# Edge indices of a graph layer: from two small loads a chunk to one load of long rows, turned by TensorE

**Profile.** How to read it: one execution, slowest core, us unless ns; L and a number is a source line. 1 busy time by engine, 2 the same in 40 slices (tenths; PEclk the granted TensorE clock), 3 DMA queues, 4 the chain that set the end, 5 groups by cost and what they waited for, 6 DMA issues and landing times.

```text
span 998.1 us, 17779 instructions
## 1 busy us (share of the span) xinstructions
PE 743.6 (75%) x4358; PEld 687.2 (69%) x4359; DVE 342.3 (34%) x1007; ACT 249.5 (25%) x604; POOL 738.6 (74%) x789
## 2 busy tenths in 40 slices
PE   0378779687787786978787968778778778768794
PEld 0267668676687776867776867768777768667684
DVE  0136533333333333333333333333333333333333
ACT  0344313121222121322121312122212122212131
POOL 5777777777777777777777777777777777777772
PEclk9989975766757667566667576675766565776756
DMA  7235443333333333334333333333334333333321
GB/s 221 60 76 120 115 97 84 90 87 87 83 90 84 90 83 91 81 93 85 89 85 89 86 88 84 90 82 92 83 91 84 90 84 91 82 92 82 71 47 30
DMA packets 90199, 88.04 MB, mean 88 GB/s; under 512 B 64914, under 2 KB 64914, under 8 KB 90052
## 3 DMA queue, kind: packets, MB, share of 16 engines
q0 software_dynamic: 25024, 38.45, 19.1%
q1 hardware_dynamic: 42288, 39.22, 14.6%
q10 hardware_dynamic: 22868, 10.15, 4.1%
HBM read 84.13 MB, written 3.61 MB: 88 GB/s over the span
## 4 chain that ended last, share of the span: by engine, by line
POOL 66%; issue 23%; DMA 3%; PE 3%; ACTq 1%; ACT 1%; POOLq 1%; DVE 1%; DVEq 0%; SPq 0%
POOL x_src L264 66%; DMA x_rest<-in_x 2%; PE ep L628 1%; ACT sums_t L313 1%; PE win L636 1%; ACTq L291 0%; ACTq L294 0%; POOLq L278 0%; PE tp L601 0%; PE tp L620 0%; DMA x_src<-in_x,src_idx 0%; ACT attr_t L321 0%; ACTq L295 0%; POOLq L275 0%; DMA src_idx<-in_src 0%
## 5 line engine op out<-in xcount | busy, mean ns | idle before, releaser
L264 POOL DMA_INDIRECT x_src<-in_x,src_idx x782 | 737.9, 944 | 243.3 <-issue 237.7
L628 PE MATMUL ep<-w_edge_t,attr_t 97*128 97x96 f32 x1564 | 324.0, 392 | 24.1 <-ACT attr_t L321 23.9
L628 PEld LDWEIGHTS ep<-w_edge_t,attr_t 97*128 97x128 f32 x1564 | 302.3, 297 | 53.9 <-ACT attr_t L321 53.6
L463 DVE TENSOR_TENSOR msg<-ep,x_src 128x384 f32<-128x384 f32 x196 | 100.8, 551 | 513.0 <-DMA x_src<-in_x,src_idx 426.8
L636 PE MATMUL win<-onehot,msg 128*96 128x96 f32 x1564 | 235.8, 334 | 2.4 <-DVE onehot L476 2.4
L636 PEld LDWEIGHTS win<-onehot,msg 128*96 128x96 f32 x1564 | 228.3, 248 | 2.6 <-ACT msg L330 2.6
L343 ACT ACTIVATE std<-mean_var,ln_eps 96x1 f32<-96x1 f32 x98 | 28.9, 295 | 671.1 <-DVE mean_var L508 657.6
L644 PE MATMUL hid<-sums_t,w_t 96*96 x196 | 48.0, 335 | 177.2 <-DVE sums_t L483 177.2
L644 PEld LDWEIGHTS hid<-sums_t,w_t 96*96 96x96 f32 x196 | 29.5, 198 | 196.7 <-issue 196.7
L620 PE MATMUL tp<-ident,attr 128*96 128x128 f32 (+1 forms) x782 | 139.8, 339 | 2.4 <-issue 2.4
L620 PEld LDWEIGHTS tp<-ident,attr 128*96 128x96 f32 (+1 forms) x782 | 113.9, 159 | 5.0 <-issue 2.5
(11 more groups left out here) (49 smaller groups left out, 83.4 us busy)
## 6 DMA issues: line engine op xcount, KB each, us to landing
attr<-in_edge_attr SPq DMA_DIRECT2D x97, 384.0 KB, 3.3
x_src<-in_x,src_idx POOLq DMA_INDIRECT x782
x_win<-in_x ACTq DMA_DIRECT2D x98, 36.0 KB
out<-y ACTq DMA_DIRECT2D x98, 36.0 KB
x_rows<-in_x ACTq DMA_DIRECT2D x1, 2304.0 KB
src_idx<-in_src SPq DMA_DIRECT2D x97, 4.0 KB
dst_idx<-in_dst SPq DMA_DIRECT2D x97, 4.0 KB, 1.8
dst_rows<-in_dst ACTq DMA_DIRECT2D x1, 388.0 KB
```

The lines of the kernel that those rows point to most:

```text
L264: nc.gpsimd.indirect_dma_start(out=x_src[s][0:pc, k, :], out_offset=None, in_=x, in_offset=bass.IndirectOffsetOnAxis(ap=src_idx[s][0:pc, k ...
L463: nc.vector.tensor_tensor(msg[s % 2][0:pc, k0:k1, :], ep[h][0:pc, 0:(k1 - k0) * F].rearrange("p (k f) -> p k f", f=F), x_src[s][0:pc, k0:k ...
L628: last = nc.tensor.matmul(ep[h][0:pc, j * F:j * F + F], attr_t[h][:, j * P:j * P + pc], w_edge_t[:], start=True, stop=True)
```

**Starting point.**

| | before |
|---|---|
| time of a run | 1001.45 us (1001.2 to 1001.7) |
| the profiled execution, its span | 998.1 us |
| TensorE (PE) busy | 743.6 us, 75% |
| GpSimd (POOL) busy | 738.6 us, 74% |
| VectorE (DVE) busy | 342.3 us, 34% |
| ScalarE (ACT) busy | 249.5 us, 25% |
| DMA | 88.04 MB in 90199 packets, mean 88 GB/s; 64914 packets under 512 B |
| chain that ended last | POOL 66%, issue 23%, DMA 3%, PE 3% |
| indirect gathers | 782, one for 128 rows |
| loads of `src_idx` and `dst_idx` | 98 each, 4.0 KB |
| load of `dst_rows` | 388.0 KB of whole chunks and 4.0 KB |

**Reference program.**

```python
ea = edge_attr @ W_edge.T + b_edge              # 100000 x 96
msg = relu(x[src] + ea)                         # a gather of 100000 rows of x
aggr = segment_sum(msg, dst, num_segments=6250)
h = relu(((1.0 + eps) * x + aggr) @ W1.T + b1)
out = layernorm(x + h @ W2.T + b2)              # over the 96 features, no scale or shift
```

**Modification.** All of `src` is loaded once by SyncE as `src_rows` (98 partitions, one for a chunk, of 1024 indices), ahead of the first `attr`. VectorE makes it float, TensorE turns it in eight transposes, and VectorE writes it as integers into `src_all` (128 x 784), from which every gather takes its column. `dst_rows` goes the same way with ScalarE in VectorE's place, into `dst_all`, and one subtraction on VectorE makes `rel_all` from it. The loads of `src_idx` and `dst_idx`, VectorE's subtraction in each chunk and two of SyncE's three waits ahead of a load are gone. GpSimd's program is straight code in place of a loop. There are eight slots in place of six, and the last chunk has 84 partitions with 8 edges each, so 8 gathers in place of 6. The last row of `dst_rows` and `src_rows` comes in two parts, 672 edges and 352 that repeat the end.

```diff
 P = 128
+Q = 128
 K = 8
 HALF = 4
 W = 96
-SLOTS = 6
+SLOTS = 8
 LN_EPS = 1e-5
...
-    CHUNK = P * K
+    CHUNK = Q * K
     FULL = E // CHUNK
     REST = E - FULL * CHUNK
-    KL = 6
-    PL = REST // KL
+    PL = REST // K
     CHUNKS = FULL + 1
     ROUNDS = FULL // SLOTS
-    assert PL * KL == REST and PL <= P and PL % 16 == 0 and CHUNKS <= P
+    BODY = Q - Q % 16
+    HEIGHTS = (PL,) * K
+    assert PL * K == REST and 0 < PL <= min(HEIGHTS) and max(HEIGHTS) <= Q and CHUNKS <= P
+    IDX_GROUP = 4
     NB = -(-N // W)
...
     def shape_of(t):
-        return (PL, KL) if isinstance(t, int) and t == CHUNKS - 1 else (P, K)
+        return (PL, K) if isinstance(t, int) and t == CHUNKS - 1 else (Q, K)
...
-        src_idx = [sb(f"src_idx{s}", [P, K], I32) for s in range(SLOTS)]
-        dst_idx = [sb(f"dst_idx{s}", [P, K], I32) for s in range(SLOTS)]
+        src_rows = sb("src_rows", [CHUNKS, CHUNK], I32)
+        src_rows_f = sb("src_rows_f", [CHUNKS, CHUNK])
+        dst_rows_f = sb("dst_rows_f", [CHUNKS, CHUNK])
+        src_all = sb("src_all", [P, CHUNKS * K], I32)
+        dst_all = sb("dst_all", [P, CHUNKS * K])
+        rel_all = sb("rel_all", [P, CHUNKS * K])
         attr = [sb(f"attr{s}", [P, K, F]) for s in range(SLOTS)]
         x_src = [sb(f"x_src{s}", [P, K, F]) for s in range(SLOTS)]
         attr_t = [sb(f"attr_t{h}", [F + 1, HALF * P]) for h in range(2)]
         msg = [sb(f"msg{m}", [P, K, F]) for m in range(2)]
-        dst_f = sb("dst_f", [P, K])
         dst_rel = sb("dst_rel", [P, K])
...
-            def load(start, s, pc, kc):
-                n = pc * kc
-                sp.dma_start(src_idx[s][0:pc, 0:kc],
-                             src[bass.ds(start, n)].rearrange("(p k) -> p k", k=kc)).then_inc(src_loaded[s], 16)
-                sp.dma_start(dst_idx[s][0:pc, 0:kc],
-                             dst[bass.ds(start, n)].rearrange("(p k) -> p k", k=kc)).then_inc(dst_loaded[s], 16)
-                sp.dma_start(attr[s][0:pc, 0:kc, :],
-                             edge_attr[bass.ds(start, n), :].rearrange("(p k) f -> p k f", k=kc)
+            sp.dma_start(src_rows[0:FULL, :], src[0:FULL * CHUNK].rearrange("(t e) -> t e", e=CHUNK)
+                         ).then_inc(src_loaded, 16)
+            sp.dma_start(src_rows[FULL:CHUNKS, 0:REST], src[FULL * CHUNK:E].rearrange("(t e) -> t e", e=REST)
+                         ).then_inc(src_loaded, 16)
+            sp.dma_start(src_rows[FULL:CHUNKS, REST:CHUNK], src[E - FILL:E].rearrange("(t e) -> t e", e=FILL)
+                         ).then_inc(src_loaded, 16)
+            def load(start, s, pc):
+                body = min(pc, BODY)
+                sp.dma_start(attr[s][0:body, :, :],
+                             edge_attr[bass.ds(start, body * K), :].rearrange("(p k) f -> p k f", k=K)
                              ).then_inc(attr_loaded[s], 16)
+                if pc > body:
+                    sp.dma_start(attr[s][body:pc, :, :],
+                                 edge_attr[bass.ds(start + body * K, (pc - body) * K), :
+                                           ].rearrange("(p k) f -> p k f", k=K)
+                                 ).then_inc(attr_loaded[s], 16)
             for s in range(SLOTS):
-                load(s * CHUNK, s, P, K)
+                load(s * CHUNK, s, Q)
             with sp.Fori(1, ROUNDS) as i:
                 for s in range(SLOTS):
                     start = sp.snap(i * (SLOTS * CHUNK) + s * CHUNK)
-                    sp.wait_ge(gathered[s], i * (16 * K))
-                    sp.sem_inc(sp_steps, 1)
                     sp.wait_ge(turned, i * (2 * SLOTS) + (2 * (s - SLOTS) + 2))
                     sp.sem_inc(sp_steps, 1)
-                    sp.wait_ge(dst_taken, i * SLOTS + (s - SLOTS + 1))
-                    sp.sem_inc(sp_steps, 1)
-                    load(start, s, P, K)
+                    load(start, s, Q)
             for t in range(ROUNDS * SLOTS, CHUNKS):
                 s, u = t % SLOTS, t - SLOTS
-                sp.wait_ge(gathered[s], 16 * K * (t // SLOTS))
                 sp.wait_ge(turned, 2 * u + 2)
-                sp.wait_ge(dst_taken, u + 1)
-                load(t * CHUNK, s, *shape_of(t))
+                load(t * CHUNK, s, shape_of(t)[0])
...
-            def gather(s, pc, kc):
-                for k in range(kc):
+            pool.wait_ge(src_ready, K // IDX_GROUP)
+            for t in range(CHUNKS):
+                s = t % SLOTS
+                if t >= SLOTS:
+                    pool.wait_ge(added, 2 * (t - SLOTS) + 2)
+                for k in range(K):
+                    pc = HEIGHTS[k] if t == CHUNKS - 1 else Q
                     nc.gpsimd.indirect_dma_start(
                         out=x_src[s][0:pc, k, :], out_offset=None, in_=x,
-                        in_offset=bass.IndirectOffsetOnAxis(ap=src_idx[s][0:pc, k:k + 1], axis=0),
+                        in_offset=bass.IndirectOffsetOnAxis(ap=src_all[0:pc, t * K + k:t * K + k + 1], axis=0),
                     ).then_inc(gathered[s], 16)
-            for s in range(SLOTS):
-                pool.wait_ge(src_loaded[s], 16)
-                gather(s, P, K)
-            with pool.Fori(1, ROUNDS) as i:
-                for s in range(SLOTS):
-                    pool.wait_ge(added, i * (2 * SLOTS) + (2 * (s - SLOTS) + 2))
-                    pool.wait_ge(src_loaded[s], i * 16 + 16)
-                    pool.sem_inc(pool_steps, 1)
-                    gather(s, P, K)
-            for t in range(ROUNDS * SLOTS, CHUNKS):
-                s = t % SLOTS
-                pool.wait_ge(added, 2 * (t - SLOTS) + 2)
-                pool.wait_ge(src_loaded[s], 16 * (t // SLOTS + 1))
-                gather(s, *shape_of(t))
...
             act.dma_start(dst_rows[0:FULL, :], dst[0:FULL * CHUNK].rearrange("(t e) -> t e", e=CHUNK)
                           ).then_inc(rows_loaded, 16)
-            act.dma_start(dst_rows[FULL:CHUNKS, :], dst[LAST_START:E].rearrange("(t e) -> t e", e=CHUNK)
+            act.dma_start(dst_rows[FULL:CHUNKS, 0:REST], dst[FULL * CHUNK:E].rearrange("(t e) -> t e", e=REST)
+                          ).then_inc(rows_loaded, 16)
+            act.dma_start(dst_rows[FULL:CHUNKS, REST:CHUNK], dst[E - FILL:E].rearrange("(t e) -> t e", e=FILL)
                           ).then_inc(rows_loaded, 16)
...
+            act.wait_ge(rows_loaded, 48)
+            nc.scalar.activation(dst_rows_f[:], dst_rows[:], ACT.Copy).then_inc(dst_floated, 1)
+            for g in range(K // IDX_GROUP):
+                act.wait_ge(dst_turned, g + 1)
+                nc.scalar.activation(
+                    dst_all[0:Q, :].rearrange("p (t k) -> p k t", k=K)[:, g * IDX_GROUP:(g + 1) * IDX_GROUP, :],
+                    tp[g][0:Q, 0:IDX_GROUP * CHUNKS].rearrange("p (k t) -> p k t", t=CHUNKS),
+                    ACT.Copy).then_inc(dst_ready, 1)
...
-            dve.wait_ge(rows_loaded, 32)
+            dve.wait_ge(src_loaded, 48)
+            nc.vector.tensor_copy(src_rows_f[:], src_rows[:]).then_inc(src_floated, 1)
+            for g in range(K // IDX_GROUP):
+                dve.wait_ge(src_turned, g + 1)
+                nc.vector.tensor_copy(
+                    src_all[0:Q, :].rearrange("p (t k) -> p k t", k=K)[:, g * IDX_GROUP:(g + 1) * IDX_GROUP, :],
+                    ep[g][0:Q, 0:IDX_GROUP * CHUNKS].rearrange("p (k t) -> p k t", t=CHUNKS)
+                ).then_inc(src_ready, 1)
+            dve.wait_ge(rows_loaded, 48)
             nc.vector.tensor_reduce(lowest[:], dst_rows[:], AX_X, ALU.min).then_inc(checked, 1)
             nc.vector.tensor_reduce(highest[:], dst_rows[:], AX_X, ALU.max).then_inc(checked, 1)
             dve.wait_ge(checked, 2)
...
+            dve.wait_ge(dst_ready, K // IDX_GROUP)
+            nc.vector.tensor_tensor(rel_all[0:Q, :].rearrange("p (t k) -> p t k", k=K),
+                                    dst_all[0:Q, :].rearrange("p (t k) -> p t k", k=K),
+                                    chunk_base[0:Q, :].unsqueeze(2).to_broadcast([Q, CHUNKS, K]),
+                                    ALU.subtract).then_inc(rel_ready, 1)
+            dve.wait_ge(rel_ready, 1)
...
-            def take_dst(t, s, uses, base, to):
-                pc, kc = shape_of(t)
-                dve.wait_ge(dst_loaded[s], uses * 16)
-                nc.vector.tensor_scalar(to[0:pc, 0:kc], dst_idx[s][0:pc, 0:kc], base[0:pc, :], None,
-                                        ALU.subtract).then_inc(dst_taken, 1)
-            def make_onehot(t):
+            def make_onehot(t, rel):
                 pc, kc = shape_of(t)
                 nc.vector.tensor_tensor(onehot[0:pc, 0:kc, :],
                                         col_f[0:pc, 0:W].unsqueeze(1).to_broadcast([pc, kc, W]),
-                                        dst_rel[0:pc, 0:kc].unsqueeze(2).to_broadcast([pc, kc, W]),
+                                        rel[0:pc, :].unsqueeze(2).to_broadcast([pc, kc, W]),
```

(57 more changed lines are left out.)

**After the run.** Run time went up by 3.8%.

| | before | after |
|---|---|---|
| time of a run | 1001.45 us (1001.2 to 1001.7) | 1040.22 us (1039.08 to 1040.33) |
| span of the profiled execution | 998.1 us | 1038.4 us |
| first gather starts | 6.62 us | 40.80 us |
| last gather ends | 982.56 us | 1019.90 us |
| gathers, mean ns | 782, 944 | 784, 944 |

The ratio is 1.0381, with a 95% interval of 1.0366 to 1.0396: the kernel is 38.8 us slower. The profiled spans differ by 40.3 us. The time of a run is 1.8 to 1.9 us over its span in the kernel after and 2.2 to 3.3 us in the kernel before, so the two differences do not agree to the last; what lies outside the span no trace shows.

A forecast was written before the change was run, and what follows sets the result against it. The prediction took GpSimd's gathers to bound the kernel from end to end. It added 21 us for a later first gather and 2.5 us for two more gathers to 1001.45 us, giving 1025 us, range 1008 to 1040.

The forecast's parts named there:

- The gathers bound the kernel, so only their start, number and spacing count: GpSimd's 782 gathers, one each 1.248 us, bound the kernel end to end; only first start, number and spacing move the end.
- The spacing stays, in straight code and without 196 small loads: GpSimd: straight code buys nothing, as the first 48 gathers were straight code already and stand 1.25 us apart.
- The way to a faster kernel that was put against it: GpSimd: without the small loads the gathers stand 0.04 us closer, 31 us in all, about 994 us; chance of faster 0.06.
- The rows of src land at about 24 us, since they go ahead of the edge features `attr`: SyncE's load of src_rows, put ahead of attr, lands at about 24 us; dst_rows, of the same shape, was released at 27.63.
- The two loads getting in each other's way: Loads of src_rows and dst_rows: if they get in each other's way, the time is up to 1040 us.
- Its lower case: Load of rows: if they spread well over the DMA engines and land by 8 us, the time is 1009 us.
- Turning costs 3.6 us, cast and all: Between landing and first gather: cast 1.22 us, turning (eight transposes, two copies) about 2.4 us; first gather near 27.6 us.
- Two more slots buy nothing: GpSimd hardly ever waited for a slot: of its 243.3 us idle, 237.7 are issue and the rest the start.
- Two more gathers cost 2.5 us: Last chunk, on GpSimd's chain: it adds two gathers, 2.5 us, though smaller ones.

**Why the prediction was right in direction and too small in size.**

**The main cause of the 38.8 us is that the first gather waits for a load that runs on a single DMA engine.** All of `src` is loaded as 97 rows of 4 KB (388 KB); so is all of `dst`, at the same time. In the kernel after, the 16 DMA engines were busy for a share of 0.06, one of sixteen, at 27 GB/s while both were in flight, and the 194 packets of 4 KB of the two loads went one at a time; the rows landed at 37.16 us, and the first gather started at 40.80 us in place of 6.62: 34.2 us of the 40.3 by which the profiled spans differ. With the load of `src` cut into 96 rows and 1 row, and nothing else changed, the rows' packets took 4.8 us in place of 33.7, the first gather started at 12.14 us and the kernel took 1011.4 us in place of 1040.2. With that one long load and a wait for it added to the kernel before, it took 1032.8 us in place of 1001.8.

- **The gathers bound the kernel, so only their start, number and spacing count.** Right. After, all of GpSimd's idle time is 238.6 us of issue behind its gathers and one wait of 39.5 us for the first; in the four variants that moved the start of the gathers, the span moved with it to within 0.9 us.
- **The spacing stays, in straight code and without 196 small loads.** Right: 944 ns and 0.30 us as before, though there were 28,046 DMA packets fewer. The way to a faster kernel that was put against it, gathers standing 0.04 us closer, did not happen. The 24 us of VectorE's work that went lay off the chain and gave nothing.
- **The rows of src land at about 24 us, since they go ahead of the edge features `attr`.** This step failed: they landed at 37.16 us. 24 was read from the same shape of load in the kernel before, `dst_rows`, released at 27.63 us, as if what it waited for were the crowd of first loads, which a place at the head of the queue would avoid. It was waiting in the main for the rate of one engine: its 98 packets of 4 KB went one at a time and filled 19.2 of the 24.2 us from the first to the last. Place does not change that: with the `attr` loads held back until the rows were there, these landed at 35.30 us and the kernel took 1038.1 us. And a second such load on the same engine makes both later: with it added to the kernel before, the reduction of `dst_rows` was released at 37.02 us in place of 27.63. The two loads getting in each other's way stood in the prediction only as the upper end, 1040 us, and it is what happened. Its lower case, rows well spread over the engines that land by 8 us and a time of 1009 us, is what the kernel with both loads cut came near: 7.12 us and 1009.95 us. The timeline of before held a hint that was not used: the load of one row behind the 97 kept ScalarE's queue in issue for 4.38 us.
- **Turning costs 3.6 us, cast and all.** The sum was right, 3.64 us from the landing to the first gather, but by luck in its parts: the cast was put at 1.22 us and took 0.69, the rest was put at 2.4 us and took 2.95.
- **Two more slots buy nothing.** Right for the gathers: in the changed kernel they waited for no slot, with eight or with six. But the two slots cost something, which no step of the prediction had: with both loads cut the kernel took 1009.95 us with eight slots and 1007.87 with six, about 0.5 of it the difference between two sets of runs, and the last store followed its tile by 1.89 us with eight and 0.30 us with six.
- **Two more gathers cost 2.5 us.** The term was right (2.50 us, measured by leaving the last chunk's two extra columns out) and incomplete. After the last gather the kernel after runs 3.0 us longer than before: about 2.0 is that last store, 1.2 the window sum (16 products at a granted clock of 0.50, the lower level of 1.2 GHz, in place of 12 at a mean of 0.69; at 0.50 both, it is 0.65), and 0.2 the larger 0/1 matrix, less some 0.4 of small differences.

The sum, in the terms of the profiled spans: the start 34.2 us where 21 was forecast, the gathers 3.2 and what follows them 3.0 where 2.5 was forecast for both; 40.3 in all where 23.5 was. So the late start is 13 us of the 17 that were missing. The time, 1040.22 us, lies 0.2 us above the upper end of the range, 1008 to 1040.

With both loads well spread the change still costs 8.2 us (1009.95 against 1001.76), 9.7 in the profiled spans: 4.2 from the later start (10.82 against 6.62), 3.0 from the gathers and 2.5 from what follows them. What stays open is why the last store is late with eight slots: the two instruction fetches in the gap ahead of it were not tied to an engine.

**What to carry to other kernels.**

Before one long load takes the place of many small ones, look at how its rows divide: 97 rows ran on one DMA engine, and the same bytes as 96 and 1 on many. The share of the DMA engines in a stretch shows it at once: 0.06 with loads in flight is one engine of sixteen. Two such loads slow each other: the one of `dst`, released at 27.63 us alone, was released at 37.02 us beside a second. And where a chain is saturated from its first link, whatever is put ahead of that link is paid in full, while small loads and waits off the chain may be left where they are.

**What the runs showed of the hardware.**

- A load of 97 rows of 4 KB moved 27 GB/s beside another of the same shape, both together; with both cut into 96 and 1 rows, the stretch from 4 to 10 us ran at 335 GB/s with all the other loads in it. A packet of 4 KB of these rows took 0.16 us in the median, and uncut no more than one at a time was under way but for 0.7 of 36 us.
- A queue's own issue stalls behind such a load: the next load on SyncE's queue stood in issue for 7.23 us, the one on ScalarE's for 9.69 us (0.32 and 0.53 us with both loads cut). So one badly divided load also holds back all that is behind it on its queue.
- GpSimd's indirect gather of 128 rows of 384 bytes takes 944 ns and follows the last by 0.30 us, in a loop and in straight code. With 84 rows in place of 128 it takes 0.93 to 0.95 us, so between these two its price is per gather and not per row. Single gathers took longer, up to 1.41 us.
- Two more slots in unrolled loop bodies cost 1.6 us in a last store that was issued late (1.89 against 0.30 us after its tile), with two fetches of instructions in the gap; the runs took 1009.95 against 1007.87 us, in two sets 0.5 us apart.
